# Rotating the attention's latents with pairs exchanged by DMA instead of a second projection

## The chip, the cores and the metric

The kernel runs on one core of one Trainium2 chip. The metric is device time in microseconds for one launch of the whole program: two feed-forward layers with routed experts and one attention layer between them. Times of a quarter of a per cent or so apart are what repeated runs of one kernel show anyway (3749.31 to 3757.67 us below).

## What is computed

The input has 16 sequences of 512 tokens with 256 channels. The reference does, in order: a half-weighted feed-forward layer, attention, and a second half-weighted feed-forward layer. Only the attention changes here:

```python
q, k, v = split(layernorm(x) @ c_attn_w.T + c_attn_b)        # 16 heads of 16
q_lat = q @ q2l_w.T + q2l_b                                  # 32 latents a head
k_lat, v_lat = k @ kv2l_w.T + kv2l_b, v @ kv2l_w.T + kv2l_b
q_lat = q_lat * cos + rotate_half(q_lat) * sin               # pairs (2j, 2j+1)
k_lat = k_lat * cos + rotate_half(k_lat) * sin
att = softmax(causal((q_lat @ wqk_w.T + wqk_b) @ k_lat.T * 32 ** -0.5))
y = (att @ v_lat) @ l2o_w.T + l2o_b
out = y @ cproj_w.T + cproj_b
```

`rotate_half` exchanges the two latents of a pair and gives one of them a minus sign; the kernel keeps the sign in its `sin` table, so that what remains is an exchange of neighbouring rows.

## The kernel before

Latents lie on the 128 partitions (four heads of 32), tokens along the free dimension (512). The work is cut into 64 quarters: sequence `i = q // 4`, and within it `c = q % 4`, four heads. Every engine walks the same list of quarters and of 11 slots in each (`all_slots`), and each engine's instructions stand in that order; semaphores join them. A slot `s` of quarter `q` holds, on TensorE:

- `scores(q, s)`: one bank of scores of quarter `q` (4 heads times 4 key tiles fill 11 banks), into one of two PSUM banks `score`; ScalarE takes it with an exponential (`exps`).
- in slots 6, 10, 1 and 2 `weighted`: probabilities times values, into `obank`. GpSimd first zeroes the masked half of the diagonal tile (`select`).
- what `ring_slot` lists, each into the next bank of a ring of five (`RING`): eleven banks of row maxima (`MAX_AT`, each `(quarters ahead, bank)`), reduced by VectorE; the latents three quarters ahead (`AHEAD`, `LATENT_AT`); the transposed output `o`; the transposed maxima `mt`; and once in four quarters the sequence's `xT`, `yT`, `proj` and `v` (`BATCH_AT`). A bank is filled again only when the item five places before has been taken (`wait_taken(pe, order[place[item] - RING])`).

Three products of six 512-wide matmuls each make the latents of a quarter: `latk_s` (keys with the pair already exchanged, from a second set of weights), `latk`, and `latq`. ScalarE copies `latk_s` out, GpSimd multiplies it with `sin` (`k_sin`) and adds it (`k_add`) to what VectorE made of `latk` and `cos`. Queries are not added: VectorE makes `rot_qc` and `rot_qs`, and the product `qk` adds them up in PSUM, with two sets of the weight Wqk (L1275 and L1276; each product in full precision is two matmul instructions). ScalarE and VectorE take `qk` as a high and a low part (`Q_HI`, L1397, and `Q_LO`, L1545), ScalarE and GpSimd do the same for the keys (`k_hi`, `k_lo`).

SyncE's queue then moves the parts into `stacks`, twelve DMAs of 128 KB for a quarter (`stack`, L1194). Its order within a quarter is fixed: `shift(q + 1)` (two small DMAs of the maxima), `stack(q + 3)`, and in the last quarter of a sequence the stores and loads of `keep_out`, `load_res` and `load_x`. TensorE waits for a whole stack ahead of its first use, the first bank of maxima of that quarter, two quarters ahead in slot 4:

```python
                    if kind == "max" and n == 0:
                        pe.wait_ge(stack_in[k % HC], 16 * 12 * (k // HC + 1))
```

and `stack(q)` itself begins with `sp.wait_ge(k_lo_ready, q + 1)` and `wait_taken(sp, ("qk", q, 0))`.

Of the kernel before, what the change touches and what calls it, by code (L numbers as in the profile page):

```python
# [564 lines left out]
def ffn_routed(nc, tag, acc, xtab, cumtab, cend_dram, a):  # L565
# [3 lines left out]
    with ExitStack() as ctx:  # L569
# [76 lines left out]
        with nc.Block() as block:  # L646
# [322 lines left out]
RING = 5  # L969
# [32 lines left out]
def ring_slot(q, s):  # L1002
# [3 lines left out]
    if s in LATENT_AT and in_quarter(q + AHEAD):  # L1006
        out.append((LATENT_AT[s], q + AHEAD, 0))
# [11 lines left out]
BY_SCALAR = ("latk_s", "v", "yT")  # L1019
LATE = ("qk", "xT")  # L1020
# [13 lines left out]
def attention(nc, tag, src, dst, a):  # L1034
    scale = float(np.float32(L ** -0.5))
    FR = mybir.dt.float32r
    with ExitStack() as ctx:
# [31 lines left out]
        xT_lo = sb("xT_lo", [P, CC, BLK], FR)  # L1069
        rot_ks = sb("rot_ks", [P, BLK])  # L1070
# [3 lines left out]
        rot_qs = sb("rot_qs", [P, BLK])  # L1074
        K_HI, K_LO, Q_HI, Q_LO = range(4)
# [26 lines left out]
        latk_w = spare0[:, 2 * P:6 * P].rearrange("p (a b n) -> p a b n", a=2, b=2)  # L1102
# [10 lines left out]
        score = [bank(f"score{b}") for b in range(2)]  # L1113
# [22 lines left out]
        k_hi_ready = sem("k_hi_ready")  # L1136
        k_rotated = sem("k_rotated")
# [7 lines left out]
        N_CONST = 20  # L1145
# [19 lines left out]
        with nc.Block() as block:  # L1165

            @block.sync
            def _(sp):
# [6 lines left out]
                for dst_, s in ((ident[:], a["ident"]), (wq_rows, a["wq_rows"]), (wk_rows, a["wk_rows"]),  # L1175
                                (latq_w, a["latq"]), (latk_w, a["latk"]), (cols[:], a["cols"]),
                                (cos[:], a["cos"]), (sin[:], a["sin"]), (sin_q[:], a["sin_q"]), (qk_w[:], a["qkw"]),
# [9 lines left out]
                def stack(q):  # L1187
                    sp.wait_ge(k_lo_ready, q + 1)
                    wait_taken(sp, ("qk", q, 0))
                    need(sp, score_ready, NB * (q - HC + 1))  # L1190
                    for h in range(4):
# [21 lines left out]
                for q in range(FIRST_QUARTER, LAST_QUARTER + 1):  # L1213
# [3 lines left out]
                    if in_quarter(q + AHEAD):  # L1217
                        stack(q + AHEAD)
# [4 lines left out]
                    if c == 3 and 2 <= i + 3 < BATCH:  # L1223
                        load_x(i + 3)
# [504 lines left out]
```

## Time and profile before

| | us |
|---|---|
| median of 3 runs (lowest, highest) | 3757.59 (3749.31, 3757.67) |
| the profiled execution: its time | 3754.21 |
| the profiled execution: span from first to last instruction | 3752.1 |
| the attention's stretch of that span, from its first load to the next layer's | 1261.6 to 2490.4 |

TensorE is busy for 94% of the span, VectorE 47%, ScalarE 32%, GpSimd 34%. Matmul's "busy" is modelled, since matmuls overlap in the array: where the text needs what a matmul costs, it takes the distance from one start to the next. PE is TensorE, DVE VectorE, ACT ScalarE, POOL GpSimd, SP SyncE's queue; L1255 is line 1255 of the kernel. Below, a quarter is always the stretch between the first bank of maxima of one quarter (`max`, bank 0, slot 4) and that of the next.

### The profile page before, as it was taken

What the parts mean: (1) busy time and instruction counts of PE and PEld (TensorE: products, weight loads), DVE (VectorE), ACT (ScalarE), POOL (GpSimd) and SP (SyncE); (2) the same over time, 40 slices, a digit from 0 to 9 for tenths busy, and PEclk for the clock granted to TensorE, in tenths of its full rate; (3) what the DMA queues carried; (4) which work ended last, traced back from release to release, by engine and by line L of the source; (5) the groups of instructions that cost most, each with busy time, mean ns of one, the idle gap of its engine ahead of it and who ended that gap; (6) DMA issues with size and microseconds to landing.
All of it is one profiled execution on the core that took longest, in us unless ns stands there. A gap on an engine that the chain in (4) does not pass through costs nothing. (4 is left out here: it accounts for less than half of the span.)

```text
span 3752.1 us, 59008 instructions
## 1 busy us (share of the span) xinstructions
PE 3510.4 (94%) x21600; PEld 2954.6 (79%) x21600; DVE 1778.0 (47%) x5946; ACT 1215.2 (32%) x2096; POOL 1262.0 (34%) x1331
## 2 busy tenths in 40 slices
PE   7999969999999689999999999969999959999998
PEld 6888859999999556666666666648888859999998
DVE  5555522332232266776777677645555423332232
ACT  3333311111111145555555554533333201111111
POOL 0000014555554334444444444410000035555553
PEclk9999979999999799999999999979999979999999
DMA  3222238788887244444444544432222167788884
GB/s 120 81 79 75 70 109 293 246 269 264 267 266 254 52 108 109 108 112 110 120 103 106 126 109 103 110 110 76 76 76 77 58 239 263 252 269 262 266 267 145
DMA packets 250702, 581.61 MB, mean 155 GB/s; under 512 B 51744, under 2 KB 174816, under 8 KB 233312
## 3 DMA queue, kind: packets, MB, share of 16 engines
q1 hardware_dynamic: 213088, 520.73, 43.2%
q0 software_dynamic: 37376, 57.71, 8.2%
q8 instruction: 149, 2.44, 0.3%
q14 instruction: 89, 0.73, 0.1%
HBM read 404.61 MB, written 71.99 MB: 127 GB/s over the span
## 5 line engine op out<-in xcount | busy, mean ns | idle before, releaser
L762 PE MATMUL r_up<-r_xT,r_w 128*128 128x160 f32 x6144 | 876.4, 301 | 7.8 <-DVE r_hT L920 6.6
L762 PEld LDWEIGHTS r_up<-r_xT,r_w 128*128 128x128 f32 x6144 | 852.6, 192 | 10.2 <-issue 9.1
L1553 DVE CUSTOM_DVE_ANT_0 at_ring<-at_ring,at_mask 128x512 f32<-128x512 f32 (+3 forms) x1024 | 484.5, 510 | 227.6 <-PE at_ring L1255 226.9
L920 DVE TENSOR_TENSOR r_hT<-r_up,r_silu 128x480 f32<-128x480 f32 x256 | 168.0, 657 | 872.3 <-ACT r_silu L827 872.3
L1411 ACT ACTIVATE at_prob<-at_score 128x512 f32<-128x512 f32 (+1 forms) x704 | 382.3, 557 | 235.3 <-PE at_score L1306 230.1
L772 PE MATMUL r_down<-r_hT,r_w 128*128 128x160 f32 x3072 | 440.6, 300 | 6.0 <-DVE r_hT L920 2.0
L772 PEld LDWEIGHTS r_down<-r_hT,r_w 128*128 128x128 f32 x3072 | 423.3, 190 | 12.8 <-issue 12.8
L827 ACT ACTIVATE r_silu<-r_up 128x480 f32<-128x480 f32 x256 | 146.0, 570 | 777.9 <-PE r_up L762 777.9
L686 POOL MEMSET r_unused<- 128x3 f32 x2 | 0.2, 105 | 1043.8 <-POOLq L224 1043.8
L341 PE MATMUL d_down<-d_w,d_hT 128*128 128x256 f32 x1536 | 339.9, 381 | 0.0
L1306 PE MATMUL at_score<-at_stacks 98*128 98x512 f32 (+3 forms) x1024 | 324.7, 369 | 13.6 <-ACT at_prob L1411 13.6
L341 PEld LDWEIGHTS d_down<-d_w,d_hT 128*128 128x128 f32 x1536 | 289.5, 190 | 42.4
L1255 PE MATMUL at_ring<-at_stacks 96*128 96x512 f32 (+3 forms) x1024 | 296.2, 352 | 20.4 <-DMA at_stacks<-at_parts 19.8
L328 PE MATMUL d_up<-d_xT_hi,d_w_hi 128*128 128x512 f32 x768 | 310.4, 404 | 4.3 <-DVE d_hT L507 2.6
L1255 PEld LDWEIGHTS at_ring<-at_stacks 96*128 96x128 f32 x1024 | 174.6, 192 | 177.3 <-DVE at_negmax L1553 79.0
L328 PE MATMUL d_up<-d_xT_hi,d_w_lo 128*128 128x512 f32 x768 | 301.0, 392 | 0.0
L328 PE MATMUL d_up<-d_xT_lo,d_w_hi 128*128 128x512 f32 x768 | 300.7, 392 | 0.0
L507 DVE TENSOR_TENSOR d_hT<-d_up,d_silu 128x512 f32<-128x512 f32 x192 | 132.2, 689 | 294.5 <-ACT d_silu L389 294.0
L1477 POOL TENSOR_SCALAR_AFFINE_SELECT at_prob<-at_prob 128x512 f32<-128x512 f32 x256 | 162.0, 636 | 300.7 <-ACT at_prob L1411 299.5
L684 POOL TENSOR_TENSOR r_unused<-r_unused 128x1 f32<-128x1 f32 x192 | 51.4, 268 | 561.6 <-issue 397.0
L1306 PEld LDWEIGHTS at_score<-at_stacks 98*128 98x128 f32 x1024 | 172.0, 190 | 58.3 <-ACT at_prob L1411 28.5
L389 ACT ACTIVATE d_silu<-d_up 128x512 f32<-128x512 f32 x192 | 114.8, 598 | 288.8 <-PE d_up L328 262.5
(199 smaller groups left out, 5464.9 us busy)
## 6 DMA issues: line engine op xcount, KB each, us to landing
r_w<-in_experts SPq DMA_DIRECT2D x128, 2304.0 KB, 10.0
at_stacks<-at_parts SPq DMA_DIRECT2D x768, 128.0 KB, 2.4
xtab<-d_xln SPq DMA_DIRECT2D x32, 512.0 KB, 3.4
d_xin<-in_x SPq DMA_DIRECT2D x16, 512.0 KB, 5.4
d_xres<-in_x SPq DMA_DIRECT2D x16, 512.0 KB, 4.6
x<-d_xout SPq DMA_DIRECT2D x16, 512.0 KB, 3.0
at_xin<-x SPq DMA_DIRECT2D x16, 512.0 KB, 5.1
at_xres<-x SPq DMA_DIRECT2D x16, 512.0 KB, 4.0
```

Of the source, the lines that this page charges most:

```text
L328: last = pe.matmul(dst[:], w[:, c, o:o + P], x[b.odd][:, c, :], start=(c == 0 and x is xT_hi and w is w1_hi), stop=(c == CC - 1 and w is w ...
L341: last = pe.matmul(down[q][:, (t % 2) * C:(t % 2 + 1) * C], hT[b.odd][:, f, t * P:(t + 1) * P], w2[:, f, :], start=(f == 0), stop=(f == FC ...
L507: dve.tensor_tensor(hT[b.odd][:, f, :], up1[f % 2][:], silu[f % 2][:], ALU.mult)\
L762: last = pe.matmul(dst[:, j * CAP:(j + 1) * CAP], w1[k][:, c, o:o + P], xT[:, c, k, :], start=(c == 0), stop=(c == CC - 1))
L772: last = pe.matmul(down[:, c * CAP:(c + 1) * CAP], w2[k][:, f, c * P:(c + 1) * P], hT[k % 2][:, f, :], start=(f == 0), stop=(f == FC - 1))
L827: act.activation(silu[s][:], up2[s][:, 0:HF * CAP], ACT.Silu).then_inc(silu_ready, 1)
L920: dve.tensor_tensor(hT[k % 2][:, s * HF:(s + 1) * HF, :], up1[s][:, 0:HF * CAP].rearrange("p (f n) -> p f n", f=HF), silu[s][:].rearrange( ...
L1255: last = pe.matmul(w[:, j * width:(j + 1) * width], stacks[k % HC][0:STACK, 1, h, t * P:(t + 1) * P], stacks[k % HC][0:STACK, 0, h, 0:widt ...
L1306: last = pe.matmul(score[n % 2][:, j * W[kt]:(j + 1) * W[kt]], st_[:, 0, h, kt * P:(kt + 1) * P], st_[:, 1, h, kt * P:BLK], start=True, st ...
L1411: act.activation(prob[kt][:, heads[0]:heads[0] + len(heads), :].rearrange("p h n -> p (h n)"), score[n % 2][:, 0:len(heads) * W[kt]], ACT. ...
L1477: pool.affine_select(prob[kt][:, :, 0:P], prob[kt][:, :, 0:P], [[0, 4], [1, P]], ALU.is_ge, 0.0, base=0, channel_multiplier=-1).then_inc(s ...
L1553: last = dve.tensor_tensor_reduce(w[:, j * width:(j + 1) * width], w[:, j * width:(j + 1) * width], mask[:, BLK - width:BLK], -1.0, 3.0e38 ...
```

## The change

- `latk_s` and its weights go. ScalarE instead copies `latk` with its bias to `lat_k`, and likewise `latq` to `lat_q`. SyncE exchanges the pairs with two DMAs each (`swap_pairs`), odd rows to even and even to odd, into `rot_ks` and `rot_qs`.
- GpSimd multiplies both with `sin` and adds both (`q_sin`, `q_add` are new), so that `qk` is one product of `rot_q` with one Wqk.
- The latents are made four quarters ahead, in slots 6 and 7; `qk` stays three ahead and moves from slot 6 to slot 4. VectorE takes `latk` and `latq` a slot later, after ScalarE (`LATE`).
- The last two banks of maxima, both in slot 2 before, have slots 2 and 3, and `mt` goes from slot 3 to slot 4. The sequence's work moves from slots 8 and 9 (`yT`: 2 and 3) to 0 and 1.
- The ring has four banks, `score` three.
- The layer norm of the next sequence is done one or more quarters earlier.

```diff
-RING = 5
+RING = 4
+SCORE = 3
...
-MAX_AT = {0: [(1, 7)], 1: [(1, 8)], 2: [(1, 9), (1, 10)], 4: [(2, 0)], 5: [(2, 1)], 6: [(2, 2)], 7: [(2, 3)],
+MAX_AT = {0: [(1, 7)], 1: [(1, 8)], 2: [(1, 9)], 3: [(1, 10)], 4: [(2, 0)], 5: [(2, 1)], 6: [(2, 2)], 7: [(2, 3)],
           8: [(2, 4)], 9: [(2, 5)], 10: [(2, 6)]}
-LATENT_AT = {0: "latk_s", 1: "latk", 3: "latq", 6: "qk"}
-BATCH_AT = {(0, 8): ("xT", 0, 1), (0, 9): ("xT", 1, 1), (1, 2): ("yT", 0, -1), (1, 3): ("yT", 1, -1),
-            (2, 8): ("proj", 0, -1), (2, 9): ("proj", 1, -1), (3, 8): ("v", 0, 1), (3, 9): ("v", 1, 1)}
+LATENT_AT = {6: ("latk", AHEAD + 1), 7: ("latq", AHEAD + 1), 4: ("qk", AHEAD)}
+BATCH_AT = {(0, 0): ("xT", 0, 1), (0, 1): ("xT", 1, 1), (1, 0): ("yT", 0, -1), (1, 1): ("yT", 1, -1),
+            (2, 0): ("proj", 0, -1), (2, 1): ("proj", 1, -1), (3, 0): ("v", 0, 1), (3, 1): ("v", 1, 1)}
...
-    if s == 3 and in_quarter(q + 1):
+    if s == 4 and in_quarter(q + 1):
         out.append(("mt", q + 1, 0))
...
-BY_SCALAR = ("latk_s", "v", "yT")
-LATE = ("qk", "xT")
+BY_SCALAR = ("v", "yT")
+LATE = ("qk", "xT", "latk", "latq")
...
+                def swap_pairs(q):
+                    for ready, swapped, x, y in ((lat_k_ready, k_swapped, lat_k, rot_ks),
+                                                 (lat_q_ready, q_swapped, lat_q, rot_qs)):
+                        sp.wait_ge(ready, q + 1)
+                        need(sp, k_rotated if x is lat_k else q_rotated, q)
+                        for odd in range(2):
+                            sp.dma_start(y[odd:P:2, :], x[1 - odd:P:2, :]).then_inc(swapped, 16)
...
                     if in_quarter(q + AHEAD):
-                        stack(q + AHEAD)
+                        stack(q + AHEAD, (0, 1))
+                    if in_quarter(q + AHEAD + 1):
+                        swap_pairs(q + AHEAD + 1)
+                    if in_quarter(q + AHEAD):
+                        stack(q + AHEAD, (2, 3))
...
-                    if c == 3 and 2 <= i + 3 < BATCH:
+                    if c == 2 and 2 <= i + 3 < BATCH:
                         load_x(i + 3)
...
                     if kind == "qk":
-                        wait_taken(pe, ("latq", k, 0))
+                        pe.wait_ge(q_rotated, k + 1)
...
                     elif kind == "qk":
-                        pe.matmul(w[:], qk_w[:, 0, :], rot_qc[:], start=True, stop=False)
-                        last = pe.matmul(w[:], qk_w[:, 1, :], rot_qs[:], start=False, stop=True)
+                        last = pe.matmul(w[:], qk_w[:], rot_q[:], start=True, stop=True)
...
-                    need(pe, exp_ready, n - 1)
+                    need(pe, exp_ready, n + 1 - SCORE)
...
+                    if kind == "latk":
+                        need(act, k_swapped, 32 * k)
                         wait_filled(act, item)
-                        act.activation(rot_ks[:], w[:], ACT.Identity, bias=lbias[:, 2, k % HC:k % HC + 1])\
-                           .then_inc(act_taken, 1)
+                        act.activation(lat_k[:], w[:], ACT.Identity, bias=lbias[:, 1, k % HC:k % HC + 1])\
+                           .then_inc(lat_k_ready, 1)
+                    elif kind == "latq":
+                        need(act, q_swapped, 32 * k)
+                        wait_filled(act, item)
+                        act.activation(lat_q[:], w[:], ACT.Identity, bias=lbias[:, 0, k % HC:k % HC + 1])\
+                           .then_inc(lat_q_ready, 1)
...
+                def q_sin(q):
+                    pool.wait_ge(q_swapped, 32 * (q + 1))
+                    st.step(pool.tensor_tensor(rot_qs[:], rot_qs[:], sin[:], ALU.mult))
+
+                def q_add(q):
+                    if q >= 1:
+                        wait_filled(pool, ("qk", q - 1, 0))
+                    wait_taken(pool, ("latq", q, 0))
+                    st.settle()
+                    pool.tensor_tensor(rot_q[:], rot_qc[:], rot_qs[:], ALU.add).then_inc(q_rotated, 1)
...
                         if s == 1:
+                            q_sin(q + AHEAD)
+                            q_add(q + AHEAD)
+                        elif s == 3:
                             k_sin(q + AHEAD)
-                        elif s == 2:
                             k_add(q + AHEAD)
...
-                    if c == 3 and s in (3, 6, 7, 9) and 1 <= i + 2 < BATCH:
-                        ln_apply(i + 2, [(3, 6, 7, 9).index(s)])
+                    if c == 2 and s in (6, 7, 9) and 1 <= i + 2 < BATCH:
+                        ln_apply(i + 2, {6: [0], 7: [1, 2], 9: [3]}[s])
...
-                    elif kind == "latq":
-                        bias = lbias[:, 0, k % HC:k % HC + 1]
-                        dve.scalar_tensor_tensor(rot_qc[:], w[:], bias, cos[:], ALU.add, ALU.mult)
-                        dve.scalar_tensor_tensor(rot_qs[:], w[:], bias, sin_q[:], ALU.add, ALU.mult).then_inc(dve_taken, 1)
```

In the set-up, the second set of key weights is no longer made (eight products, L1332, and eight columns of L1338 fewer), and the constant `sin_q` is no longer loaded.

## Rows read from the trace of the kernel before

**Rows 1.** Windows: busy time of each engine, granted clock, DMA share.
```profile
1700.00:1770.40 70.40, 68.42 (x416) 46.37 (x415) 50.28 (x179) 37.21 (x69) 31.77 (x34) 1.00 0.47 114
...
1339.00:1345.00 6.00, 6.00 (x14) 3.70 (x15) 2.69 (x13) 0.64 (x1) 2.09 (x2) 0.52 0.02 4
...
2447.00:2451.00 4.00, 4.00 (x19) 1.96 (x19) 2.19 (x12) 0.98 (x2) 0.00 (x0) 0.57 0.00 0
...
1352.00:1360.00 8.00, 6.50 (x34) 3.95 (x32) 6.23 (x21) 3.17 (x6) 3.83 (x4) 1.00 0.60 154
```

**Rows 2.** Waits from 1350 to 2480 us: total, times, longest.
```profile
PE at_ring L1272 <- DVE at_xT_lo L1539: 14.6, 15, 1.0
...
PE at_ring L1255 <- DMA at_stacks<-at_parts: 8.8, 9, 2.7
```

**Rows 3.** Timeline of TensorE: start, duration, instruction, idle time before it.
```profile
1338.84 1.54 PE L1255 MATMUL at_ring<-at_stacks 96*128 96x512 f32 x5 [3.90 <-DMA at_stacks<-at_parts]
...
1705.58 0.40 PE L1272 MATMUL at_ring<-at_xT_hi,at_lk_hi 128*128 128x512 f32 x1
...
1706.97 0.39 PE L1306 MATMUL at_score<-at_stacks 98*128 98x512 f32 x1
...
1712.62 0.41 PE L1255 MATMUL at_ring<-at_stacks 96*128 96x512 f32 x1
...
1715.16 0.50 PE L1255 MATMUL at_ring<-at_stacks 96*128 96x512 f32 x1
1715.50 1.02 PE L1275 MATMUL at_ring<-at_rot_qc,at_qk_w 128*128 128x512 f32 x2
1716.36 1.02 PE L1276 MATMUL at_ring<-at_rot_qs,at_qk_w 128*128 128x512 f32 x2
...
1721.13 0.50 PE L1255 MATMUL at_ring<-at_stacks 96*128 96x512 f32 x1
...
2446.32 0.50 PE L1255 MATMUL at_ring<-at_stacks 96*128 96x512 f32 x1 [2.72 <-DMA at_stacks<-at_parts]
```

**Rows 4.** Timeline of SyncE's queue: start, time until the last is issued.
```profile
1709.61 0.59 SPq L1210 DMA_DIRECT2D x<-at_xres  x1
1712.93 0.38 SPq L1206 DMA_DIRECT2D at_xres<-x  x1
...
1719.37 7.72 SPq L1194 DMA_DIRECT2D at_stacks<-at_parts  x12
...
1809.54 9.02 SPq L1194 DMA_DIRECT2D at_stacks<-at_parts  x12
...
2436.67 7.72 SPq L1194 DMA_DIRECT2D at_stacks<-at_parts  x12
```

**Rows 5.** Timeline of VectorE, and of ScalarE (one row), in the same quarter.
```profile
1713.85 0.27 DVE L1559 CAST at_m_both<-at_ring 16x128 fp32r<-16x128 f32 x1
...
1714.36 0.68 DVE L1553 CUSTOM_DVE_ANT_0 at_ring<-at_ring,at_mask 128x512 f32<-128x512 f32 x1
...
1715.06 0.29 DVE L1553 CUSTOM_DVE_ANT_0 at_ring<-at_ring,at_mask 128x128 f32<-128x128 f32 x1
...
1716.01 0.25 DVE L1575 RECIPROCAL at_orec<-at_ring 128x16 f32<-128x16 f32 x1
...
1718.56 0.75 DVE L1545 SCALAR_TENSOR_TENSOR at_parts<-at_ring,at_cols,at_parts 128x512 fp32r<-128x512 f32 x1
...
1721.66 0.70 DVE L1553 CUSTOM_DVE_ANT_0 at_ring<-at_ring,at_mask 128x512 f32<-128x512 f32 x1 [0.39 <-PE at_ring L1255]
...
1717.41 0.69 ACT L1397 ACTIVATE at_parts<-at_ring,at_cols 128x512 fp32r<-128x512 f32 x1 [2.65 <-PE at_ring L1276]
```

**Rows 6.** Groups by line and shape on GpSimd, 1700 to 1770.4 us: busy, mean ns.
```profile
L1477 POOL TENSOR_SCALAR_AFFINE_SELECT at_prob<-at_prob 128x512 f32<-128x512 f32 x16 | 10.1, 634 | 17.4 <-ACT at_prob L1411 17.3
...
L1462 POOL TENSOR_TENSOR at_rot_ks<-at_rot_ks,at_sin 128x512 f32<-128x512 f32 x4 | 5.2, 1288 | 13.2 <-ACT at_rot_ks L1383 13.2
```

**Rows 7.** Timeline of TensorE in the set-up.
```profile
1282.01 2.05 PE L1332 MATMUL at_ring<-at_prob 128*128 128x128 f32 x16 [0.45 <-DVE at_lq_lo L1597]
```

More of the change, by code:

```diff
@@ L1112, in attention @@
         ring = [bank(f"ring{b}") for b in range(RING)]
-        score = [bank(f"score{b}") for b in range(2)]
+        score = [bank(f"score{b}") for b in range(SCORE)]
         obank = bank("obank")
@@ L1136, in attention @@
         k_hi_ready = sem("k_hi_ready")
+        lat_k_ready = sem("lat_k_ready")
+        lat_q_ready = sem("lat_q_ready")
+        k_swapped = sem("k_swapped")
+        q_swapped = sem("q_swapped")
+        q_rotated = sem("q_rotated")
         k_rotated = sem("k_rotated")
@@ L1185, in _, with stack @@
                 assert n + 2 == N_CONST
[L1187 to L1191, printed above, removed]
+                def swap_pairs(q):
[5 more added lines that the diff above has]
+                            sp.dma_start(y[odd:P:2, :], x[1 - odd:P:2, :]).then_inc(swapped, 16)
+                def stack(q, heads):
+                    if 0 in heads:
+                        sp.wait_ge(k_lo_ready, q + 1)
+                        wait_taken(sp, ("qk", q, 0))
+                        need(sp, score_ready, NB * (q - HC + 1))
+                    for h in heads:
                         rows = slice(L * h, L * (h + 1))
@@ L1236, in fill @@
                     if kind == "qk":
-                        wait_taken(pe, ("latq", k, 0))
-                    if kind == "latk_s" and k % HC == 0:
+                        pe.wait_ge(q_rotated, k + 1)
+                    if kind == "latk" and k % HC == 0:
                         wait_taken(pe, ("xT", k // HC, 1))
@@ L1547, in take @@
                         return
+                    if kind == "latk":
+                        need(dve, k_rotated, k)
+                        dve.wait_ge(lat_k_ready, k + 1)
+                        dve.scalar_tensor_tensor(rot_kc[:], w[:], lbias[:, 1, k % HC:k % HC + 1], cos[:],
+                                                 ALU.add, ALU.mult).then_inc(dve_taken, 1)
+                        return
+                    if kind == "latq":
+                        need(dve, q_rotated, k)
+                        dve.wait_ge(lat_q_ready, k + 1)
+                        dve.scalar_tensor_tensor(rot_qc[:], w[:], lbias[:, 0, k % HC:k % HC + 1], cos[:],
+                                                 ALU.add, ALU.mult).then_inc(dve_taken, 1)
+                        return
                     wait_filled(dve, item)
@@ L1687, in laid_out @@
                 rows = slice(64 * half + HD * h, 64 * half + HD * (h + 1))
-                lat[rows, half, 0, L * h:L * (h + 1)] = w.T
-                lat[rows, half, 1, L * h:L * (h + 1)] = w[pair].T
-        m[name] = lat if name == "latk" else lat[:, :, 0]
+                lat[rows, half, L * h:L * (h + 1)] = w.T
+        m[name] = lat
     qkw = np.zeros((P, P), np.float32)
@@ L1693, in laid_out @@
         qkw[L * h:L * (h + 1), L * h:L * (h + 1)] = f["L0_attn_wqk_w"].T
-    m["qkw"] = np.stack([qkw, qkw[np.arange(P) ^ 1]], 1)
+    m["qkw"] = qkw
     qb, kb = f["L0_attn_q2l_b"], f["L0_attn_kv2l_b"]
```

119 lines of the change are left out of this document (50 added, 69 removed).

## The prediction

> **What bounds the kernel now.** I read the page first (TensorE busy nearly everywhere), then the windows of the attention, the waits, and the timelines of TensorE, SyncE's queue and VectorE in one quarter, to see which of them has room. In the middle of the attention TensorE is busy for 68.42 of 70.40 us, four quarters, at full clock [rows 1]. Its waits are small: 14.6 us in all for `xT_lo`, 8.8 us in all for a stack [rows 2]. So TensorE's own work sets the pace. A quarter can be measured from end to end: the first bank of maxima of quarter 1 starts at 1338.84 and that of quarter 63 at 2446.32 [rows 3], which is 1107.48 us for 62 quarters, 17.86 us each.
>
> A second thing runs round once a quarter, and it decides this case. I call it the loop. The first bank of maxima waits for its stack; `qk` stands behind it on TensorE; when `qk` has been taken, SyncE issues the next stack; when that has landed, the next first bank can start. Its length before: first bank at 1712.62, stack from 1719.37 [rows 3, 4], 6.75 us. Twelve issues take 7.72 us, 0.643 each [rows 4]. In the last quarter the issues end at 2436.67 + 7.72 = 2444.39 and TensorE, which was waiting, starts at 2446.32 [rows 3, 4]: 1.9 us from the last issue's end to the matmul. Sum 6.75 + 7.72 + 1.9 = 16.4 us. The loop is thus only 1.5 us shorter than TensorE's quarter, which is why the stack is waited for 9 times already.
>
> **TensorE's part.** `latk_s` goes: six matmuls from 1705.58 to 1706.97, 1.39 us. Of the two products of `qk` one goes: 1716.36 - 1715.50 = 0.86 us [rows 3]. Together 2.25 us a quarter. The first latents of a sequence waited about 1 us for `xT_lo`, 14.6 / 62 = 0.24 us a quarter [rows 2]; in the new order `xT` stands five slots ahead of them, so this goes too. TensorE alone would then need 17.86 - 2.25 - 0.24 = 15.4 us.
>
> **VectorE, ScalarE, GpSimd.** VectorE loses one pass of 0.75 us a quarter (the size of the one at 1718.56 [rows 5]) and ScalarE gains one of 0.69 us (as at 1717.41 [rows 5]); with 50.3 and 37.2 us busy of 70.4 [rows 1] neither is near its limit. GpSimd gains two passes of 1.29 us each [rows 6]: 31.8 + 4 x 2.6 = 42 us of some 66, cover enough in sum. Its order matters more: once the queries' exchange has landed come `q_sin`, `q_add`, `k_sin`, `k_add`, 4 x 1.29 = 5.2 us, then ScalarE's `k_hi`, the first `select` (0.63 [rows 6]), and `k_lo` (1.29). I come back to it below.
>
> **The loop after the change**, counted from the start of the first bank.
> - `qk` starts 0.34 us later (1715.50 - 1715.16 [rows 3]), since it now follows in the same slot. Before, it was 2.88 us (1715.50 - 1712.62). Its single product ends for ScalarE 1.05 us later (1717.41 - 1716.36 [rows 3, 5]), at 1.39.
> - VectorE takes the low part only after three other things. The first bank itself is ready 0.53 us after its start (1721.13 to 1721.66 [rows 3, 5]) and takes 0.70 (1714.36 to 1715.06). Then `mt`, filled after `qk`: 0.34 + 0.86 + 0.53 = 1.73, and its two steps take 0.51 (1713.85 to 1714.36), to 2.24. Then four heads of the next bank, 0.95 (1715.06 to 1716.01), to 3.19, then the low part, 0.75, to 3.94 [rows 5]. The stack starts at 4.0 instead of 6.75.
> - Sixteen issues instead of twelve, because `swap_pairs` stands between the two halves of the stack on the same queue. The trace shows no such exchange. Each moves 128 KB, as a stack's DMA does, so I take the same price, 0.643; the bounds are 0.38 (the cheapest issue in the rows) and 0.75 (9.02 / 12, the stretched burst at 1809.54) [rows 4]; four at 0.38 would take 1.1 us off the loop, four at 0.75 add 0.4. 16 x 0.643 = 10.3 us. Bursts run from 7.72 to over 9 us; 29 of the 57 bursts that the timeline shows whole are at 7.75 or less, the mean over all 57 is 8.12, that is 0.676 each, or 10.8 us for sixteen.
> - 1.9 us to the matmul.
>
> Sum: 4.0 + 10.3 + 1.9 = 16.2 at best, 16.7 with the mean burst. So the loop is about as long as it was (16.4): what it wins by the earlier `qk`, 2.75 us, it gives for four more issues. TensorE's work falls below it. I expect the loop to become the bound, and TensorE to stand before the first bank of maxima for 1 to 2.5 us in quarters with little else. Quarters with `proj` or `v` stay near the loop's length by TensorE's own work, for which I add 0.1, and another 0.1 for half clock after a long wait (below): 16.9 us a quarter.
>
> The Trainium skill ("DMA: Bandwidth & Descriptors", Issuing engines are not separate DMA queues) says the time an engine needs to start a DMA is usually small beside the DMA. Here DMA engines are 47% busy while one queue's issues fill 8 of 17.9 us, so the row weighs against it; by the rule the exchange would be hidden, which is the first rival.
>
> The other moves (layer norm a quarter earlier, a third bank for scores, the sequence's work in slots 0 and 1) add and remove no instruction. Their cover is TensorE's wait for the stack; where that is gone I would charge them with as much as `xT_lo` cost, 0.24 us a quarter.
>
> **What is queued behind the exchange.** On SyncE six issues of the stack wait behind the queries' exchange, and that waits for ScalarE's copy of `latq`. From first bank to third bank TensorE took 1715.16 - 1712.62 = 2.54 us; with `qk` and `mt` in between, 3.5. There the ring of four bites: the bank is the one `qk` had, free at 3.94. Then 0.34, `latk` 1.39, about 0.45 for scores and a bank, `latq` 1.39: 7.5; copy 0.69 and 0.2 of lag: ready at 8.4. SyncE comes to it after eight issues, at 4.0 + 5.1 = 9.1. It is in time by 0.7 us. The exchange lands at 9.1 + 1.3 + 1.9 = 12.3; GpSimd's chain of 5.2, `k_hi` 0.65, `select` 0.63 and `k_lo` 1.29 ends at 20.1, or 3.4 after the next first bank at 16.7, and the stack starts at 4.0. In time by 0.6. In the last quarter of a sequence a store is issued and a load waits for it (1709.61 to 1713.31 [rows 4], 3.7 us): 16.2 + 3.7 = 19.9, or 3.2 of the next quarter; in time too. Each margin is thin, so errors lengthen the loop rather than shorten it.
>
> **Ends.** The set-up loses some 2 us of products [rows 7] and a constant, about 3 us. The first filling gains two exchanges (1.3 us each), their landing (1.9) and two GpSimd passes (2.6), about 7 us. Net +4.
>
> **Sum.** The profiled execution took 3754.2 us (span 3752.1), a little under the median of 3757.6. 3754.2 - 62 x (17.86 - 16.9) + 4 = 3698.7: **3698 us**. A measurement here can tell about 0.3%, 11 us, from no change.
>
> **Rivals.**
> - *The queue is not the bound*: exchanges cost little or overlap, and TensorE sets 15.4 us. 3754.2 - 62 x 2.46 + 4 = 3606. For it: DMA engines have room. Against it: it needs four issues in about 2.5 us less than the rows give sixteen. Chance 0.14.
> - *The clock makes it slower.* A wait of 2.72 us before a first bank was followed by a clock of 0.57 in the four us after it, that is, some 3.4 us at 1.2 GHz; a wait of 3.90 by 0.52 over six us, 5.8 us at half; a wait in the window from 1352 to 1360 (1.50 idle of 8.0) by none [rows 1, 3]. I expect waits of up to 2.5 us, between these. Half clock after the first bank stretches `latk` and `latq`: 3.4 us of it add 1.7, so `latq` is ready at 10.1, SyncE stands for 1.0 us, and the loop is 17.7. It decides when half clock lasts over 3.8 us in every quarter (1.9 us more for TensorE, loop 17.86). With 5.8 us, as after the wait of 3.90, `latq` is ready at 11.3, the loop 18.9, and the time 3754.2 + 62 x 1.04 + 4 = 3823. Against it: in quarters with `proj` and `v` TensorE hardly waits. Chance 0.15. The Trainium skill ("TensorE: Matmul & The Clock Gate", HAM oscillation) describes bursts of matmuls that each start cold after a wait for a DMA; here the two long waits agree, the short one does not.
> - *Nothing comes of it*: thin margins all break by about 1 us, loop 17.4 to 18, 3725 to 3767. Chance 0.09.
> - *The loop as summed*, 16.2 to 17.4: chance 0.62, by itself 3655 to 3730.
>
> Faster is the first, the last and about 0.04 of the third: 0.80. Same 0.07, slower 0.13 (a clock that falls only in some quarters ends at no change). The range 3612 to 3775 leaves out most of the first rival and the far end of the second.
>
> **What would show it.** In the profile after: `qk` one product of 0.86 us and no `latk_s`; bursts of sixteen issues in 10.3 to 10.8 us; first banks 16.2 to 17.4 us apart; TensorE's largest wait is the stack at L1255's successor, 1 to 2.5 us in quarters with `xT` and `yT`. Wrong would be: no wait for stacks (first rival), SyncE waiting for `lat_q_ready` with a clock well under 1.00 (second), or first banks that wait for GpSimd's `k_lo`.

## The result, and the profile after

In the runs shown with the change it took 3740.98 us (median of 6, 3737.62 to 3745.86) against 3756.59 us (6 runs, 3749.31 to 3758.6) for the kernel before: ratio 0.9964, 95% interval 0.9951 to 0.9977. The time fell by 0.36%, some 16 us, where 59 were forecast. The profiled execution took 3744.44 us.

Windows of the kernel after (from:to, length, busy time of TensorE, its weight loads, VectorE, ScalarE, GpSimd, then granted clock, DMA share, GB/s). The first answers to the first of [rows 1]:

```profile
1700.00:1770.40 70.40, 65.33 (x388) 44.12 (x388) 48.30 (x175) 38.92 (x73) 42.41 (x43) 0.93 0.56 143
...
1345.00:2445.00 1100.00, 998.12 (x5935) 673.68 (x5934) 756.19 (x2713) 603.98 (x1119) 641.82 (x637) 0.93 0.54 140
...
1822.99:1840.32 17.33, 15.84 (x109) 11.27 (x108) 11.66 (x43) 10.74 (x21) 15.37 (x17) 1.00 0.50 126
...
1856.90:1860.00 3.10, 3.10 (x9) 1.83 (x9) 1.31 (x4) 1.54 (x3) 2.79 (x3) 0.57 0.43 118
```

The same stretch of the kernel before:

```profile
1345.00:2445.00 1100.00, 1061.83 (x6409) 719.78 (x6407) 778.74 (x2743) 576.47 (x1056) 492.35 (x513) 1.00 0.46 111
```

TensorE is now idle for 102 of 1100 us instead of 38, and the mean clock over that stretch is 0.93 instead of 1.00. The work left TensorE; part of what it gained came back as waits, and part as half clock (a granted clock of 0.50, the lower of TensorE's two, 1.2 instead of 2.4 GHz).

Waits of TensorE after, 1350 to 2480 us, against [rows 2]:

```profile
PE at_ring L1276 <- DMA at_stacks<-at_parts: 63.7, 38, 3.5
PE at_score L1323 <- ACT at_prob L1428: 18.2, 14, 2.9
PE at_ring L1276 <- DVE at_parts L1572: 8.8, 37, 0.3
PE at_ring L1276 <- DVE at_negmax L1592: 8.0, 13, 1.4
```

The same kind of wait in the kernel before, for exponentials:

```profile
PE at_score L1306 <- ACT at_prob L1411: 13.6, 33, 0.6
```

The wait for `xT_lo` is gone and that for the stack has grown from 8.8 to 63.7 us, as forecast. The third line (VectorE's low part of `qk`) is the ring of four, which the forecast named. Not forecast were the long waits in the other two: up to 2.9 us for exponentials, where none was over 0.6 before, and up to 1.4 us for maxima.

Timeline of TensorE after, against [rows 3]: first banks of maxima, `qk` (L1293), and two waits further down the quarter.

```profile
1342.89 0.79 PE L1276 MATMUL at_ring<-at_stacks 96*128 96x512 f32 x1 [3.83 <-DMA at_stacks<-at_parts]
...
1822.99 0.39 PE L1276 MATMUL at_ring<-at_stacks 96*128 96x512 f32 x1
1823.22 1.02 PE L1293 MATMUL at_ring<-at_rot_q,at_qk_w 128*128 128x512 f32 x2
...
1840.32 0.50 PE L1276 MATMUL at_ring<-at_stacks 96*128 96x512 f32 x1 [1.20 <-DMA at_stacks<-at_parts]
1840.65 1.02 PE L1293 MATMUL at_ring<-at_rot_q,at_qk_w 128*128 128x512 f32 x2
...
1856.90 0.50 PE L1276 MATMUL at_ring<-at_stacks 96*128 96x512 f32 x1 [2.37 <-DMA at_stacks<-at_parts]
1857.23 1.82 PE L1293 MATMUL at_ring<-at_rot_q,at_qk_w 128*128 128x512 f32 x2
...
1872.84 0.45 PE L1276 MATMUL at_ring<-at_stacks 96*128 96x384 f32 x1 [1.32 <-DVE at_negmax L1592]
1874.46 0.79 PE L1323 MATMUL at_score<-at_stacks 98*128 98x512 f32 x1 [1.18 <-ACT at_prob L1428]
...
1876.35 1.91 PE L1293 MATMUL at_ring<-at_rot_q,at_qk_w 128*128 128x512 f32 x2
...
2437.58 0.80 PE L1276 MATMUL at_ring<-at_stacks 96*128 96x512 f32 x1 [1.53 <-DMA at_stacks<-at_parts]
```

From 1342.89 to 2437.58 are 62 quarters of 17.66 us, where 17.86 were and 16.9 forecast. `qk` shows the clock: 1.02 us at full speed after a wait of 1.20, 1.82 after a wait of 2.37, 1.91 after two waits of 1.32 and 1.18. The length of the wait alone does not decide it: at 2282.16 the first bank came after a wait of 2.71 us, and the clock stayed at 1.00:

```profile
2282.16:2290.00 7.84, 7.61 (x41) 5.32 (x42) 5.91 (x22) 3.17 (x7) 4.08 (x6) 1.00 0.61 162
```

SyncE's queue after, against [rows 4]:

```profile
1826.86 3.88 SPq L1211 DMA_DIRECT2D at_stacks<-at_parts  x6
1830.83 1.19 SPq L1201 DMA_DIRECT2D at_rot_ks<-at_lat_k  x2
1832.12 1.18 SPq L1201 DMA_DIRECT2D at_rot_qs<-at_lat_q  x2
1833.34 5.18 SPq L1211 DMA_DIRECT2D at_stacks<-at_parts  x6
...
1862.22 4.62 SPq L1211 DMA_DIRECT2D at_stacks<-at_parts  x6
```

In the quarter at full clock the first and the last term of the loop are as summed, and the issues are longer: 1822.99 to 1826.86, 3.87 us; sixteen issues to 1838.52, 11.66 instead of 10.3 to 10.8; first bank at 1840.32, 1.80 later. Two exchanges issue in 1.2 us, the price of two stack issues. In the quarter from 1856.90 the stack starts not 3.9 but 5.3 us after its first bank.

ScalarE after, in the hole from 1871 to 1875 (no row of before answers to it):

```profile
1868.17 1.28 ACT L1387 ACT_TABLE_LOAD   x1
1872.29 0.20 ACT L1387 ACTIVATE at_std<-at_varp 128x4 f32<-128x4 f32 x1 [2.84 <-DVE at_varp L1554]
1872.52 1.28 ACT L1428 ACT_TABLE_LOAD   x1
1873.81 0.60 ACT L1428 ACTIVATE at_prob<-at_score 128x512 f32<-128x512 f32 x1
```

This is the layer norm of a later sequence. From 1868.17 to 1873.81, 5.6 us, ScalarE makes no exponential: a table load, a wait of 2.84 for VectorE's variance, a square root, a table load back. VectorE's statistics (1.40 us and the steps behind them) hold the maxima up too. These are TensorE's waits of 1.32 and 1.18, at the end of the quarter that began at 1856.90; the next one begins at 1875.93, at half clock. The Trainium skill ("ScalarE: Activation LUTs", What ACT_TABLE_LOAD costs) gives a load as about 1283 ns; both rows agree.

**The loop in numbers.** For each quarter of a timeline I took the three terms of the forecast's sum: from the first bank of maxima to the first issue of the stack, from there to the end of the last issue, and on to the next first bank. The table has their means over the 61 quarters between 1330 and 2445 us that show all twelve issues (58 in one kernel). To the right is the mean of the whole quarter by the quarter it ends at, `c = 0` to `3`. The expectations below also name these intervals by the sequence's work in them: `v` is the one into `c=1`, `xT` into `c=2`, `yT` into `c=3`, `proj` into `c=0`; the list in that of act_swap_ln_k is in the table's order.

| kernel | to stack | issues | to next | sum | c=0 | c=1 | c=2 | c=3 |
|---|---|---|---|---|---|---|---|---|
| forecast | 4.0 | 10.3 to 10.8 | 1.9 | 16.2 to 16.7 | | | | |
| after | 4.67 | 10.87 | 2.15 | 17.69 | 18.51 | 16.88 | 17.02 | 18.41 |
| ln_back | 4.48 | 10.89 | 2.01 | 17.38 | 17.84 | 16.82 | 17.07 | 17.84 |
| fill_wait | 4.38 | 10.91 | 2.11 | 17.40 | 18.36 | 17.11 | 16.95 | 17.19 |
| ln_back_fill | 4.10 | 10.92 | 1.97 | 16.99 | 17.14 | 16.85 | 17.05 | 16.92 |
| ln_back_fill_k | 4.01 | 10.93 | 1.97 | 16.91 | 16.91 | 16.80 | 16.88 | 17.05 |
| ln_back_fill_more | 4.56 | 12.19 | 1.94 | 18.69 | 18.51 | 18.40 | 19.27 | 18.55 |
| ring5 | 4.55 | 10.88 | 2.57 | 18.00 | 18.59 | 17.00 | 16.93 | 19.57 |
| act_swap | 4.84 | 8.78 | 4.16 | 17.77 | 18.99 | 17.40 | 16.13 | 18.69 |
| act_swap_ln | 5.05 | 8.79 | 3.91 | 17.75 | 19.90 | 17.28 | 16.45 | 17.44 |
| act_swap_ln_k | 4.41 | 8.76 | 3.87 | 17.05 | 18.57 | 17.03 | 15.82 | 16.85 |
| q_by_act | 4.42 | 9.52 | 2.90 | 16.84 | 18.00 | 16.72 | 16.01 | 16.67 |
| k_by_act | 4.37 | 10.42 | 2.24 | 17.03 | 17.40 | 16.80 | 16.45 | 17.52 |

Two of four quarters after the change are as forecast, 16.88 and 17.02. The other two take 18.4 to 18.5: one, into `c=3`, begins with the long wait, the other, into `c=0`, behind the layer norm.

Both begin at half clock. In 28 of the 61 quarters the two matmuls of `qk` took more than 1.3 us instead of 1.02: in 11 of the 15 that begin with the long wait, in all 15 behind the layer norm, and in 2 of the other 31. In these 28 the stack started 5.45 us after the first bank in the mean, in the other 33 4.02 us, the 4.0 of the forecast.

### The profile page after: what moved, and what is told of

The parts are those of the page before. It is cut to its first block and busy times, and to the rows that moved or that the text cites. A ratio compares the mean times of both kernels' runs of the same rounds, so it can differ in the third digit from the quotient of the medians.

```text
span 3742.7 us, 58630 instructions
## 1 busy us (share of the span) xinstructions
PE 3427.0 (92%) x21064; PEld 2895.6 (77%) x21064; DVE 1747.5 (47%) x5879; ACT 1242.0 (33%) x2158; POOL 1419.1 (38%) x1459
## 5 line engine op out<-in xcount | busy, mean ns | idle before, releaser
L1428 ACT ACTIVATE at_prob<-at_score 128x512 f32<-128x512 f32 (+1 forms) x704 | 374.7, 562 | 144.9 <-PE at_score L1323 140.8
L1276 PE MATMUL at_ring<-at_stacks 96*128 96x512 f32 (+3 forms) x1024 | 327.8, 376 | 98.2 <-DMA at_stacks<-at_parts 79.5
L1276 PEld LDWEIGHTS at_ring<-at_stacks 96*128 96x128 f32 x1024 | 196.2, 210 | 262.9 <-DMA at_stacks<-at_parts 93.9
L1323 PE MATMUL at_score<-at_stacks 98*128 98x512 f32 (+3 forms) x1024 | 313.6, 359 | 18.7 <-ACT at_prob L1428 18.2
L1323 PEld LDWEIGHTS at_score<-at_stacks 98*128 98x128 f32 x1024 | 187.3, 198 | 72.6 <-ACT at_prob L1428 35.1
```

Source lines behind the costliest of these rows:

```text
L1276: last = pe.matmul(w[:, j * width:(j + 1) * width], stacks[k % HC][0:STACK, 1, h, t * P:(t + 1) * P], stacks[k % HC][0:STACK, 0, h, 0:widt ...
L1323: last = pe.matmul(score[n % SCORE][:, j * W[kt]:(j + 1) * W[kt]], st_[:, 0, h, kt * P:(kt + 1) * P], st_[:, 1, h, kt * P:BLK], start=True ...
L1428: act.activation(prob[kt][:, heads[0]:heads[0] + len(heads), :].rearrange("p h n -> p (h n)"), score[n % SCORE][:, 0:len(heads) * W[kt]], ...
```

## The experiments

Each was timed against the kernel before on the same chip, whose medians were 3753.96 to 3755.92 us.

**ln_back** moves the layer norm back to the quarter it had; all else is the kernel after.

```diff
-                    if c == 2 and 2 <= i + 3 < BATCH:
+                    if c == 3 and 2 <= i + 3 < BATCH:
                         load_x(i + 3)
...
-                    if s == 10 and q % HC == 0 and 1 <= q // HC + 2 < BATCH:
+                    if s == 10 and q % HC == 1 and 1 <= q // HC + 2 < BATCH:
                         std_of(q // HC + 2)
...
-                        if c == 0:
+                        if c == 1:
                             ln_stats(i + 2)
```

(`ln_scale` from `c == 1` to `2` and GpSimd's `ln_apply` from `c == 2` to `3` likewise.)

> The changed kernel, with the next sequence's layer norm (statistics, square root with its two table loads, scaling, load) back in the quarters where it was before, one quarter later. In the changed kernel the intervals between first banks of maxima are 16.7 (into the quarter with v), 17.0 (xT), 18.6 (yT) and 18.5 us (proj), and the 3741 us come from the last two. Theory 1, half clock: TensorE's wait for the stack before the xT quarter's first bank halves the clock for 3.4 to 6.8 us after it, and with yT only the first of two falls is affected here: the yT interval stays near 18.1, since qk itself runs at half clock and the stack starts 1.4 us later; time 3720 to 3741, clock in the attention at most 0.95. Theory 2, layer norm: the table loads and statistics in the yT quarter are the loss, and their clock fall with them; both long intervals fall to about 17, time near 3690 and clock over 0.97. Theory 3, ring of four: no change, 3741.

Measured 3725.38 us (3707.86 to 3734.55), ratio 0.9913, 0.988 to 0.9947. The quarter into `c=0`, which had the layer norm before it and now has it inside, falls from 18.51 to 17.84, that into `c=3` from 18.41 to 17.84. The waits for exponentials go, all but one of 3.4 us, and what they hid comes up:

```profile
PE at_ring L1276 <- DMA at_stacks<-at_parts: 91.3, 48, 3.8
```

That is 91.3 us for the stack instead of 63.7. The layer norm's place cost something, and was not all: 19 quarters begin at half clock instead of 28, still 11 of 15 behind the long wait, and 6 of 15 into `c=0`.

The rows show why the two places differ. In the kernel after, the sequence's work beside the layer norm is `yT`, four transposes at a time; in ln_back it is `proj`, eight matmuls at a time:

```profile
1868.72 0.60 PE L1306 MATMUL at_ring<-at_ident,at_ytok 128*128 128x128 f32 x4
```

```profile
1872.60 1.89 PE L1311 MATMUL at_ring<-at_wp,at_yT 128*128 128x256 f32 x8
```

The first is from the kernel after, the second from ln_back; each stands there twice. In the kernel before, the latent products stood there. With `proj` there TensorE waits for exponentials once in the whole stretch instead of 14 times. No run changed this work alone.

**fill_wait** puts ten matmuls whose results are overwritten into the first bank's own place, ahead of the wait for the stack, in the quarters whose wait is long.

```diff
-                    if kind == "max" and n == 0:
-                        pe.wait_ge(stack_in[k % HC], 16 * 12 * (k // HC + 1))
...
+                    if kind == "max" and n == 0:
+                        if k % HC == 2 and k >= HC:
+                            for _ in range(10):
+                                pe.matmul(w[:], lq_hi[:, 0, 0, :], lq_hi[:, 0, :, :].rearrange("p c n -> p (c n)"),
+                                          start=True, stop=True)
+                        pe.wait_ge(stack_in[k % HC], 16 * 12 * (k // HC + 1))
```

> The changed kernel, with ten more 512-wide matmuls (2.3 us, on constants, into the bank that the first maxima overwrite) put before TensorE's wait for the stack in every xT quarter: the wait is the same, but TensorE works through it. They compute nothing that is used. Theory 1, half clock: the clock stays full after this wait, the next interval (yT) falls from 18.6 to about 17.0, the others stay; 16 times 1.6, time about 3715. Theory 2, layer norm alone: the yT interval stays at 18.6, time 3741 or a little slower. Theory 3, ring of four: 3741.

Measured 3722.52 us (3715.39 to 3722.76), ratio 0.9906, 0.9889 to 0.9922. Work that nobody needs makes the kernel 18 us faster. The quarter that follows the filled wait, into `c=3`, falls from 18.41 to 17.19; half clock begins one of these 15 quarters instead of 11. That behind the layer norm, into `c=0`, stays at 18.36, and 14 of its 15 still begin at half clock. So two things are at work, each in its own quarter.

One more thing can be read here. The quarter of 17.19 us still has the layer norm's hole at its end (TensorE waits 1.2 us for exponentials and 0.6 for maxima in the mean). The hole itself is thus nearly covered by the loop; what it costs shows in the quarter behind it.

**ln_back_fill** does both, with the matmuls in `k % HC in (2, 3)`.

> Both together: layer norm back one quarter later, and ten unused matmuls before the wait for the stack in the xT and the yT quarters. Theories 1 and 2 together: clock 1.00 throughout, all four intervals near the loop of SyncE's issues, 16.7 to 17.0 us, so four sum to 67.4 instead of 70.7 us; 16 times 3.3, time about 3690. If the ring of four or GpSimd's longer chain were the loss (theory 3), the intervals stay over 18 at full clock, time above 3725.

Measured 3700.39 us (3697.22 to 3708.93), ratio 0.986, 0.9844 to 0.9877, some 10 us over the expected 3690. All four quarters are at 16.9 to 17.1, and 4 of 61 begin at half clock. Its timeline of TensorE in a quarter with the ten matmuls (L1272), and windows of it:

```profile
1852.94 2.44 PE L1272 MATMUL at_ring<-at_lq_hi 128*128 128x512 f32 x10
1855.95 0.50 PE L1280 MATMUL at_ring<-at_stacks 96*128 96x512 f32 x1 [0.57 <-DMA at_stacks<-at_parts]
```

```profile
1345.00:2445.00 1100.00, 1028.45 (x6422) 711.23 (x6423) 771.55 (x2762) 621.37 (x1152) 659.29 (x656) 0.98 0.55 145
...
1855.95:1860.00 4.05, 3.81 (x23) 2.09 (x24) 3.22 (x14) 1.97 (x4) 3.15 (x3) 1.00 0.02 3
```

The stack comes no sooner behind its issues (1.97 us, 2.01 in ln_back). TensorE works through most of the wait, and the clock behind it is 1.00, where in the kernel after it was 0.57 behind the wait of 2.37.

**ring5** gives the ring its fifth bank back and takes one from `score`: `RING = 5`, `SCORE = 2`, the set-up's products in `ring[4]`.

> The changed kernel with five banks in the ring and two for scores, as before the change. Theories 1 and 2: the ring's waits (a bank's weights waited 57 us in all for VectorE's low part of qk) lie beside the wait for the stack, so nothing is gained, and with two score banks the table loads bite harder; 3735 to 3755. Theory 3, ring of four: those waits go, 57 us of them or half, 3690 to 3715.

Measured 3757.98 us (10 runs, 3749.39 to 3769.52), ratio 1.0007, 0.9994 to 1.002: the change's gain is gone. Waits of TensorE:

```profile
PE at_score L1323 <- ACT at_prob L1428: 63.0, 78, 3.6
PE at_ring L1276 <- DMA at_stacks<-at_parts: 50.6, 30, 5.4
```

Waits for exponentials rise from 18.2 to 63.0 us, most of it in the quarter with the layer norm, into `c=3`, which takes 19.57 instead of 18.41. The edit changes two things at once: 17 us is what the third bank for scores is worth beyond whatever the fifth bank of the ring gives. That the ring of four was not where the time went is shown by ln_back_fill, which has it and runs at 16.99 us a quarter.

**before_ln_early** asks what the layer norm's move costs in the kernel before, where the latents stand in slots 0, 1 and 3. The edit is the reverse of that of ln_back.

> The kernel before, with only the layer norm moved as in the change, one quarter earlier. If the gap of ScalarE's table loads was covered by the latent products that stood in slots 0, 1 and 3 of the old order (theory 2 says that it lost this cover), nothing changes here: 3750 to 3762. If the earlier quarter itself is at fault, it costs as in the change, 1.5 to 2 us in 16 quarters: 3780 or more.

Measured 3760.89 us (10 runs, 3756.97 to 3766.7), ratio 1.0021, 1.0011 to 1.003: 7 us. The same move that costs 15.6 us in the kernel after (3740.98 against 3725.38, from two comparisons) costs less than half of it here. This fits a hole that the latent products used to cover; what covers it was not shown by itself. TensorE's waits for exponentials did not rise with the move (5.6 us against 13.6), those for the stack did (20.2 against 8.8), and the clock stayed at 0.99 to 1.00 in all four quarters: the half clock behind the hole, which the kernel after has, is missing here.

**act_swap** takes the exchange off SyncE's queue: ScalarE issues the four DMAs right behind its two copies. **act_swap_ln** is the same with ln_back's edit.

```diff
+                def swap(q, ready, swapped, rotated, x, y):
+                    act.wait_ge(ready, q + 1)
+                    need(act, rotated, q)
+                    for odd in range(2):
+                        act.dma_start(y[odd:P:2, :], x[1 - odd:P:2, :]).then_inc(swapped, 16)
...
                            .then_inc(lat_k_ready, 1)
+                        swap(k, lat_k_ready, k_swapped, k_rotated, lat_k, rot_ks)
...
                            .then_inc(lat_q_ready, 1)
+                        swap(k, lat_q_ready, q_swapped, q_rotated, lat_q, rot_qs)
...
-                    if in_quarter(q + AHEAD + 1):
-                        swap_pairs(q + AHEAD + 1)
```

> The changed kernel, with the four exchange DMAs of a quarter issued from ScalarE's queue right after its copies of latk and latq, so that SyncE issues only the twelve of a stack. Theory loop (SyncE's sixteen issues bound the quarters in which nothing else goes wrong, and its wait starts the clock's fall): the loop shrinks by 4 x 0.64 = 2.6 us to about 14, TensorE hardly waits for a stack any more, the clock stays near 1.00 but for the layer norm's gap; quarters take what TensorE needs, 14.5 to 16.5 and 16.5 to 17.5 into the yT quarter; time 3600 to 3650. Rival: the issues cost ScalarE 2.4 us a quarter and come between its exponentials, which then are late; gain under 40 us, time over 3700, waits of scores for exponentials up.

> The same with the layer norm back one quarter later. Theory loop with theory 2: all four intervals at TensorE's own work, 14 to 16.5 us, sum near 61 to 63 instead of 70.7; time 3585 to 3630. Rival (ScalarE too late): 3690 or more.

Measured 3740.65 us (3738.2 to 3747.33), ratio 0.9961, 0.9947 to 0.9976, and 3741.7 us (3740.49 to 3745.72), ratio 0.997, 0.9955 to 0.9984. Both expectations of a gain missed; the times of the rivals (over 3700, and 3690 or more) came. The loop did lose its issues, 8.8 us instead of 10.9, but the quarter stayed at 17.75. Waits of act_swap_ln, and its GpSimd and SyncE in one quarter:

```profile
ACT at_parts L1418 <- POOL at_rot_k L1479: 122.0, 57, 4.5
...
PE at_ring L1266 <- DMA at_stacks<-at_parts: 21.2, 26, 1.9
```

```profile
1837.84 1.29 POOL L1483 TENSOR_TENSOR at_rot_qs<-at_rot_qs,at_sin 128x512 f32<-128x512 f32 x1 [1.11 <-DMA at_rot_qs<-at_lat_q]
1839.29 1.28 POOL L1490 TENSOR_TENSOR at_rot_q<-at_rot_qc,at_rot_qs 128x512 f32<-128x512 f32 x1 [0.17 <-POOL at_rot_qs L1483]
1840.53 1.29 POOL L1474 TENSOR_TENSOR at_rot_ks<-at_rot_ks,at_sin 128x512 f32<-128x512 f32 x1
1841.97 1.28 POOL L1479 TENSOR_TENSOR at_rot_k<-at_rot_kc,at_rot_ks 128x512 f32<-128x512 f32 x1
1843.20 0.64 POOL L1500 TENSOR_SCALAR_AFFINE_SELECT at_prob<-at_prob 128x512 f32<-128x512 f32 x1
1844.06 1.28 POOL L1495 TENSOR_TENSOR at_parts<-at_rot_k,at_parts 128x512 fp32r<-128x512 f32 x1 [0.22 <-ACT at_parts L1418]
```

```profile
1845.40 8.50 SPq L1203 DMA_DIRECT2D at_stacks<-at_parts  x12
```

TensorE's wait for the stack is small now. ScalarE's `k_hi` waits 122.0 us for GpSimd's sum of k, in ScalarE's own order, with exponentials behind it. GpSimd's chain runs 7.5 us from `q_sin` at 1837.84 to the end of `k_lo` at 1845.34, nearly without a gap, and the stack starts 0.06 us later. In 33 of 61 quarters `k_lo` was, as here, the last thing to end before the stack's first issue; in the kernel after it was 3 of 61, and VectorE's low part of `qk` in all others. The rival's sign came as well: TensorE waited 38.1 us for exponentials, in ln_back 3.4.

**act_swap_ln_k** and **ln_back_fill_k** test whether that chain is what binds, by one line: the product of k with the sines ahead of that of q.

```diff
                         if s == 1:
+                            k_sin(q + AHEAD)
                             q_sin(q + AHEAD)
                             q_add(q + AHEAD)
                         elif s == 3:
-                            k_sin(q + AHEAD)
                             k_add(q + AHEAD)
```

> The version with the exchange issued by ScalarE and the layer norm back in its old quarter, and with GpSimd's product of k with the sines moved ahead of that of q, so that the sum of k is done one product (1.3 us) sooner. If GpSimd's chain in front of ScalarE's k_hi sets the pace there, the four intervals (19.7, 17.2, 16.3, 17.4) fall by up to 1 us each and the time to 3680 to 3715 us. If ScalarE's own queue, held by the issues, sets it, nothing changes: about 3740 us.

> The version with the layer norm back in its old quarter and the unused products in TensorE's wait, with GpSimd's product of k with the sines moved ahead of that of q. If SyncE's 16 issues a quarter set the pace, as the loop says, 1.3 us less on GpSimd changes nothing: 3695 to 3705 us. If GpSimd's chain into k_lo is late for the stack's issues, the quarters get 0.3 to 0.8 us shorter: 3650 to 3680 us.

Measured 3707.65 us (3699.56 to 3721.14), ratio 0.9888, 0.9867 to 0.9908, and 3691.12 us (3689.47 to 3698.52), ratio 0.9837, 0.982 to 0.9853. With the exchange on ScalarE, one pass earlier on GpSimd gives 34 us: the chain did bind there. It was not all: TensorE still waits 39.0 us for exponentials. Where SyncE issues everything the medians differ by some 9 us, a little more than "nothing" (3695 to 3705) and far less than the other theory's 3650 to 3680; the two kernels' runs overlap (3697.22 to 3708.93 and 3689.47 to 3698.52), so that the 9 us are not clear. `k_lo` was last in 8 of 61 quarters in ln_back_fill and in none with `k_sin` first: the issues bind, the chain follows close behind.

**ln_back_fill_more** makes the loop longer: one more 128 KB transfer in each exchange, into a buffer that nobody reads.

```diff
+                        sp.dma_start((more_k if x is lat_k else more_q)[:], x[0:P:2, :]).then_inc(swapped, 16)
```

(and the waits on `k_swapped` and `q_swapped` count 48 where they counted 32.)

> The version with the layer norm back and the unused products, with one more 128 KB transfer in each exchange on SyncE's queue, of data that nobody reads: 18 issues in the loop instead of 16. If the issues set the pace, each quarter gets two of them longer, 2 x 0.64 = 1.3 us, intervals near 18.2 us and 62 x 1.3 = 80 us more: about 3780 us. If something else does, about 3700 us.

Measured 3813.79 us (3799.86 to 3816.95), ratio 1.0151, 1.0126 to 1.0176. SyncE's queue:

```profile
1826.10 3.88 SPq L1213 DMA_DIRECT2D at_stacks<-at_parts  x6
1830.07 1.18 SPq L1202 DMA_DIRECT2D at_rot_ks<-at_lat_k  x2
1831.30 0.60 SPq L1203 DMA_DIRECT2D at_more_k<-at_lat_k  x1
1831.99 1.18 SPq L1202 DMA_DIRECT2D at_rot_qs<-at_lat_q  x2
1833.22 1.51 SPq L1203 DMA_DIRECT2D at_more_q<-at_lat_q  x1
1834.77 4.19 SPq L1213 DMA_DIRECT2D at_stacks<-at_parts  x6
```

The issues grow from 10.92 to 12.19 us, by 1.27 where 1.3 was expected: two issues on that queue lengthen every quarter by two issues. The time rose by 113 us and not 80, because the first term grew too, by 0.46 us. For the most part this is the clock: 17 of 61 quarters begin at half clock instead of 4, 10 of them behind a first bank with `c=1`, whose wait has no unused matmuls and is now 2.1 us in the mean.

**q_by_act** and **k_by_act** split the exchange: two of the four issues on ScalarE, two on SyncE, with ln_back's edit and `k_sin` first, without unused matmuls.

```diff
-                    for ready, swapped, x, y in ((lat_k_ready, k_swapped, lat_k, rot_ks),
-                                                 (lat_q_ready, q_swapped, lat_q, rot_qs)):
+                    for ready, swapped, x, y in ((lat_k_ready, k_swapped, lat_k, rot_ks),):
...
                            .then_inc(lat_q_ready, 1)
+                        swap(k, lat_q_ready, q_swapped, q_rotated, lat_q, rot_qs)
```

> The changed kernel with the layer norm back in its old quarter, GpSimd's product of k with the sines first, no unused products, and the two issues of q's exchange moved from SyncE's queue to ScalarE's: 14 issues in SyncE's loop. By the loop a quarter is 3.9 + 14 x 0.65 + 1.9 = 14.9 us on SyncE, less than the 15.4 us that TensorE needs alone, so intervals of 15.5 to 16.0 us with few stack waits and hardly any half clock, 62 x (16.85 - 15.75) = 68 us less than the version with the unused products: 3610 to 3650 us. If ScalarE's two issues hold its copies and exponentials up instead, as its four did, the intervals stay at 16.5 to 17.2 us and the time at 3690 to 3720 us.

> The same with the two issues of k's exchange on ScalarE's queue and q's left on SyncE's. By the loop also 14 issues, 15.5 to 16.0 us a quarter, 3610 to 3650 us. If the order of arrival counts (q's sines, for which SyncE's two issues come behind six of the stack, then reach GpSimd no sooner than before), it stays at 16.5 to 17.2 us and 3690 to 3720 us.

Measured 3687.96 us (3683.83 to 3697.7), ratio 0.9826, 0.9808 to 0.9844, and 3693.65 us (3688.06 to 3696.42), ratio 0.9831, 0.9815 to 0.9848. Neither reaches 3610 to 3650. Windows of q_by_act:

```profile
1345.00:2445.00 1100.00, 996.79 (x6136) 668.09 (x6135) 812.35 (x2788) 623.40 (x1156) 652.29 (x653) 0.96 0.56 147
```

Its issues fall to 9.52 us, near the 14 x 0.65 = 9.1 assumed, and the quarter into `c=2` takes 16.01. But that into `c=0` takes 18.00, and the clock is 0.96: the half clock that the unused matmuls had kept away is back, in 10 of 61 quarters. The first term is 4.42 instead of 4.0. What sets the last 2 us of the quarter into `c=0` stays open; it is not the stack, for which TensorE does not wait there, while it is busy for 17.1 of the 18.0 us. In k_by_act the issues stay at 10.42 us, because SyncE now waits for ScalarE's copy of `latq`, 40.6 us in all. The split with unused matmuls was not tried. Of all kernels q_by_act has the lowest median, 1.7% under the kernel before; the intervals of ln_back_fill_k and k_by_act overlap its own.

## Why the prediction was wrong, by its steps

- **TensorE's waits and products.** Right. `latk_s` and one product of `qk` are gone, the wait for `xT_lo` too. TensorE alone fell below the loop in most quarters, as the waits for the stack show.
- **The loop.** Right in its three terms wherever TensorE ran at full clock and no layer norm stood in the way: 4.10 + 10.92 + 1.97 in ln_back_fill, against 4.0 + 10.3 to 10.8 + 1.9; the issues came out at the upper end and a little over. That the issues bind was tested by adding two (12.19).
- **Ends.** Right: the first bank of quarter 1 starts at 1342.89 instead of 1338.84, 4.05 us later, where 4 was put. Only this net was measured, not the 3 us off and 7 us on that made it up.
- **The price of half clock, 0.1 us a quarter.** This step failed, and with the next one it carries most of the miss. It was read from the argument that waits of 1 to 2.5 us lie between the rows that lost the clock and the one that did not. After the wait of 2.37 the clock was 0.57 for 3.1 us, `qk` took 1.82 instead of 1.02, and the stack started 5.3 us after the first bank instead of 3.9. The quarter into `c=3` became 18.41 instead of 17, 1.4 us, in one quarter of four. Filling the wait gives 18 us back. Over all quarters half clock begins 28 of 61 and puts 1.43 us into the first term of each (5.45 against 4.02), which is 0.66 us a quarter where 0.1 was put.
- **"Other moves add and remove no instruction", with TensorE's wait as their cover.** This failed too. The wait that was to cover the layer norm lies in slot 4, at the first bank; the layer norm's hole begins in slot 10, where ScalarE and VectorE make TensorE stand for 1.3 and 1.2 us. As idle time it was covered, as the 17.19 us of fill_wait show: TensorE stands there instead of at the next first bank. But the next quarter starts at half clock (`qk` 1.91 us at 1876.35), in all 15 cases, and lasts 18.51. That it is the clock which makes it long, and not the late exponentials, is read from its first term (5.48 us) and not shown by a run of its own. Moving the layer norm back gives 16 us, less than its part, because half clock then follows the stack's wait in 6 of the 15.
- **Together.** 62 x (17.66 - 16.9) = 47 us; the profiled execution stands 46 above the forecast (3744.4 against 3698). With both repaired the time is 3700, the quarter 16.99. That this comes so near the forecast is partly luck: the 16.9 held 0.1 for half clock, which is nearly gone there (4 of 61 quarters), and the issues took 0.1 more than its 10.8.
- **The rivals.** "The queue is not the bound" fell with ln_back_fill_more. The clock's rival had the right cause and the wrong path: it let `latq` be late for SyncE, which would have stretched the issues; SyncE waited 0.9 us in all for it, the issues stayed at 10.87, and what grew was the way from first bank to stack. "Nothing comes of it" named the size that came, 17.4 to 18, but by thin margins on SyncE and GpSimd, and in the kernel after those held: GpSimd's `k_lo` was last in 3 of 61 quarters, and SyncE's wait for `latq` is the 0.9 us. The ring of four, which the text feared, shows as waits of 0.3 us at most, 8.8 us in all.
- **The margin of 0.6 us on GpSimd's chain** was real: as soon as the queue got shorter (act_swap_ln), the chain took its place, and a pass moved ahead was worth 34 us.

## What to carry to other kernels

When a change turns the bound from a busy engine to a loop of waits, sum the loop, but then look at what each wait does to TensorE's clock just behind it, and whether the loop's first step is a matmul: here the half clock then lengthened the loop itself. An edit that adds no instruction still moves a hole, so look for the work that covered it in its own slot, not for idle time anywhere in the quarter. Before shortening the longest chain, sum the next one to the same precision.

## What the runs showed of the hardware

- Unused matmuls in a wait for a DMA made the kernel faster: 2.44 us of them ahead of a stack, and a clock of 1.00 behind it instead of 0.57; alone 3740.98 to 3722.52 us, with the layer norm moved 3725.38 to 3700.39.
- An issue of 128 KB from one part of SBUF to another took 0.59 us of SyncE's queue (1.18 for two) while the 16 DMA engines were about half busy (0.54 over the attention). The Trainium skill ("DMA: Bandwidth & Descriptors", Issuing engines are not separate DMA queues) says that issuing from several engines saves only that time, usually small beside the transfer. Here it was not small, and it set the pace of the attention: two more issues a quarter on the same queue cost 113 us (1.27 of the 1.70 us a quarter are issues, most of the rest half clock), and two fewer (q_by_act against ln_back, which also moves `k_sin`) gained 37.
